# Attention over fields: V beside T in the same PSUM banks, on all four quarters of TensorE, with ScalarE's and GpSimd's work reordered

## The diff under test

- V's products were ten, five pairs of samples by two, on two quarters of the array (rows and columns of the same half). They now run over all four quarters: the pairs 0 to 2 read the upper half's rows, the pairs 3 and 4 the lower half's, from xbd or from the swapped copy xsw, with weights held for both halves. Their outputs lie behind and ahead of T's in T's two banks; T's second half moves to column 640. The freed bank makes a second one for the input's transposes.
- T's eviction waits for V as well. The exponential stands ahead of the two V evictions.
- The ten transposes of the input come in two lumps of five (before 4, 3, 3); the second stands behind V, and its eviction behind V's.
- The input's permutation (xint from xin) moves from ScalarE to GpSimd, behind the scatter of the output in step 1.

```diff
-XT_LUMPS = [(0, 4), (4, 3), (7, 3)]
+XT_LUMPS = [(0, 5), (5, 5)]
+V_PAIRS = [(0, 1, 2), (3, 4)]
+V0, T1 = 512 - 3 * E, 512 + 2 * E
...
+        ps_tv = ps_t2[:, :, :].rearrange("p a c -> p (a c)")
+        ps_xt = ps_t2[:, 2:4, :]
+        ps_v = ps_tv[:, V0:T1].rearrange("p (q e) -> p q e", e=E)
...
@@ GpSimd
+                    if u == 1 and "xt" in on:
+                        pool.wait_ge(S["x_in"], (t + 1) * 32)
+                        pool.sem_inc(S["pool_go"], 1)
+                        ge(pool, S["xt_mm"], t * 2)
+                        pool.sem_inc(S["pool_go"], 1)
+                        nc.gpsimd.tensor_copy(xint[0:NP, :, :, :].rearrange("p f s e -> p s f e"), xin[0:NP, :, :, :]
+                                              ).then_inc(S["xc_done"], 1)
...
@@ ScalarE
-                    if "xt" in on and u == 1:
-                        act.wait_ge(S["x_in"], (t + 1) * 32)
-                        ge(act, S["xt_mm"], t * 3)
-                        nc.scalar.activation(
-                            xint[0:NP, :, :, :].rearrange("p f s e -> p s f e"), xin[0:NP, :, :, :], ACT.Copy
-                        ).then_inc(S["xc_done"], 1)
...
                     if "xt" in on and u == 3:
                         x_out(t, 0, on)
-                    if "xt" in on and u == 4:
-                        x_out(t, 2, on)
                     if "front" in on:
                         c, b = chunk(t, u), BUF3[u]
                         act.wait_ge(S["t_mm"], c + 1)
+                        ge(act, S["v_mm"], c)
...
-                    if "xt" in on and u == 3:
-                        x_out(t, 1, on)
                     if lagged(on, u, 1):
                         c, b = chunk(t, u, 1), (u - 1) % U
+                        act.wait_ge(S["sub_done"], c + 1)
+                        nc.scalar.activation(e_sb[0:TOK, b, :, 0:F], e_sb[0:TOK, b, :, 0:F], ACT.Exp
+                                             ).then_inc(S["e_exp"], 1)
                         act.wait_ge(S["v_mm"], c + 1)
                         ge(act, S["av_mm"], c - 4)
                         for s in range(2):
...
                         last.then_inc(S["v_ev"], 1)
-                        act.wait_ge(S["sub_done"], c + 1)
-                        nc.scalar.activation(e_sb[0:TOK, b, :, 0:F], e_sb[0:TOK, b, :, 0:F], ACT.Exp
-                                             ).then_inc(S["e_exp"], 1)
+                    if "xt" in on and u == 3:
+                        x_out(t, 1, on)
...
@@ TensorE
-                    if "xt" in on and u == 3:
-                        x_turn(t, 1)
...
-                        for q in range(PC):
-                            for s in range(2):
-                                k = slice(s * E, (s + 1) * E)
-                                last = nc.tensor.matmul(ps_v[s * E:s * E + F, q * E:(q + 1) * E],
-                                                        xbd[k, b, q, s, :], wv[k, :], start=True, stop=True)
+                        for i in range(3):
+                            for r in range(2):
+                                for e in range(2):
+                                    if i < len(V_PAIRS[r]):
+                                        q, k = V_PAIRS[r][i], slice(r * E, (r + 1) * E)
+                                        xs = xbd[k, b, q, e, :] if r == e else xsw[k, b, q, :]
+                                        last = nc.tensor.matmul(ps_v[e * E:e * E + F, q, :], xs, wv[k, e, :],
+                                                                start=True, stop=True)
                         last.then_inc(S["v_mm"], 1)
+                    if "xt" in on and u == 3:
+                        x_turn(t, 1)
...
-                    if "xt" in on and u == 3:
-                        x_turn(t, 2)
```

More of the change, by code:

```diff
@@ L124, in sem @@
             return ctx.enter_context(nc.semaphore(name))
-        ps_s, ps_pt, ps_v, ps_y, ps_bk, ps_xt = (
+        ps_s, ps_pt, ps_y, ps_bk = (
             ctx.enter_context(nc.psum_tensor(n, [P, 512], F32))
-            for n in ("ps_s", "ps_pt", "ps_v", "ps_y", "ps_bk", "ps_xt"))
-        ps_t2 = ctx.enter_context(nc.psum_tensor("ps_t2", [P, 2, 512], F32))
+            for n in ("ps_s", "ps_pt", "ps_y", "ps_bk"))
+        ps_t2 = ctx.enter_context(nc.psum_tensor("ps_t2", [P, 4, 512], F32))
         ps_t = ps_t2[:, 0, :]
-        a_banks = [(ps_t2[:, 1, :], ps_xt), (ps_y, ps_bk)]
+        ps_tv = ps_t2[:, :, :].rearrange("p a c -> p (a c)")
+        ps_xt = ps_t2[:, 2:4, :]
+        ps_v = ps_tv[:, V0:T1].rearrange("p (q e) -> p q e", e=E)
+        a_banks = [(ps_xt[:, 0, :], ps_xt[:, 1, :]), (ps_y, ps_bk)]
         ident = sb("ident", [P, P])
         perm_id = sb("perm_id", [P, P])
-        wv = sb("wv", [P, E])
+        wv = sb("wv", [P, 2, E])
         a_tab = sb("a_tab", [P, D, H, E])
@@ L260, in _ @@
                     c0 = r * E + s * HD
-                    sp.dma_start(wv[s * E:(s + 1) * E, r * HD:(r + 1) * HD],
-                                 w_v[:, h * HD:(h + 1) * HD]).then_inc(S["wvr_in"], 16)
+                    for k in range(2):
+                        sp.dma_start(wv[k * E:(k + 1) * E, s, r * HD:(r + 1) * HD],
+                                     w_v[:, h * HD:(h + 1) * HD]).then_inc(S["wvr_in"], 16)
                     sp.dma_start(wres[s * E:(s + 1) * E, c0:c0 + HD],
@@ L303, in body @@
                     if "front" in on and u == 1:
-                        sp.wait_ge(S["xt_ev"], t // ITS * (ITS * 3))
+                        sp.wait_ge(S["xt_ev"], t // ITS * (ITS * 2))
                         sp.sem_inc(S["sp_go"], 1)
@@ L451, in body @@
                         affine(t - 12, 0)
-            over_blocks(pool, {"x0": (0, 1), "seventh": (6, 7), "x": (0, NI - 1), "front": FRONT,
+            over_blocks(pool, {"x0": (0, 1), "xt": XT, "seventh": (6, 7), "x": (0, NI - 1), "front": FRONT,
                         "lag": LAG, "ln": LN, "first ln": (12, 13), "out": OUT, "first out": (13, 14)}, body)
@@ L639, in _ @@
             act.wait_ge(S["act_c"], 2 + D)
-            act.wait_ge(S["wvr_in"], 8 * 16)
+            act.wait_ge(S["wvr_in"], 12 * 16)
             act.sem_inc(S["setup_act"], 1)
@@ L647, in x_out @@
                 f0, nf = XT_LUMPS[g]
-                act.wait_ge(S["xt_mm"], t * 3 + g + 1)
+                act.wait_ge(S["xt_mm"], t * 2 + g + 1)
                 if "lag" in on and g == 0:
@@ L654, in x_out @@
                         act.wait_ge(xb_in[b], (t - 5) * 64)
+                xv = ps_xt[:, :, :].rearrange("p a (f q) -> p q (a f)", f=4)
                 nc.scalar.activation(
                     xt[:, bass.ds(t // ITS % 2 * NP, NP), bass.ds(t % ITS * FI + f0, nf)],
-                    ps_xt[:, 0:nf * NP].rearrange("p (f q) -> p q f", f=nf), ACT.Copy).then_inc(S["xt_ev"], 1)
+                    xv[:, 0:NP, 0:nf], ACT.Copy).then_inc(S["xt_ev"], 1)
             def square(k, s):
@@ L710, in body @@
                         act.wait_ge(S["t_mm"], c + 1)
+                        ge(act, S["v_mm"], c)
                         ge(act, S["s_mm"], c - AGO3[u] + 1)
                         nc.scalar.activation(t_sb[:, b, :, :, :],
-                                             ps_t2[:, :, 0:HW_].rearrange("p r (q i) -> p q r i", q=PC),
+                                             ps_tv[:, 0:2 * T1].rearrange("p (r c) -> p r c", r=2)[:, :, 0:HW_].rearrange(
+                                                 "p r (q i) -> p q r i", q=PC),
                                              ACT.Copy).then_inc(S["t_ev"], 1)
-                    if "xt" in on and u == 3:
-                        x_out(t, 1, on)
                     if lagged(on, u, 1):
                         c, b = chunk(t, u, 1), (u - 1) % U
+                        act.wait_ge(S["sub_done"], c + 1)
+                        nc.scalar.activation(e_sb[0:TOK, b, :, 0:F], e_sb[0:TOK, b, :, 0:F], ACT.Exp
+                                             ).then_inc(S["e_exp"], 1)
                         act.wait_ge(S["v_mm"], c + 1)
@@ L723, in body @@
                             last = nc.scalar.activation(
-                                vbd[r, b, :, :, s, :],
-                                ps_v[r, 0:PC * E].rearrange("p (q h d) -> p q h d", q=PC, h=H), ACT.Copy)
+                                vbd[r, b, :, :, s, :], ps_v[r, :, :].rearrange("p q (h d) -> p q h d", h=H), ACT.Copy)
                         last.then_inc(S["v_ev"], 1)
-                        act.wait_ge(S["sub_done"], c + 1)
-                        nc.scalar.activation(e_sb[0:TOK, b, :, 0:F], e_sb[0:TOK, b, :, 0:F], ACT.Exp
-                                             ).then_inc(S["e_exp"], 1)
+                    if "xt" in on and u == 3:
+                        x_out(t, 1, on)
             over(act, {"first": (0, 1), "xt": XT, "front": FRONT, "seventh": (6, 7),
@@ L773, in x_turn @@
                 f0, nf = XT_LUMPS[g]
-                ge(pe, S["xt_ev"], t * 3 + g)
+                ge(pe, S["xt_ev"], t * 2 + g)
```

(6 more changed lines are left out.)

## The program it belongs to

```python
keys = jnp.einsum('bfe,eo->bfo', inputs, W_key)
values = jnp.einsum('bfe,eo->bfo', inputs, W_Value)
querys = jnp.einsum('bfe,beo->bfo', inputs, W_Query_domains[idx])
# two heads of 32
scores = jnp.einsum('bihd,bjhd->bhij', q, k) / np.sqrt(HD).astype(np.float32)
attn = jax.nn.softmax(scores, axis=-1)
out = jnp.einsum('bhij,bjhd->bihd', attn, v).reshape(b, f, e)
out = jax.nn.relu(out + jnp.einsum('bfe,eo->bfo', inputs, W_Res))
out = layernorm(out) * gamma + beta      # eps 1e-6
```

## The kernel as it stood

| what | value |
|---|---|
| median time | 8062.55 us |
| profiled execution, its own time | 8058.88 us |
| span of the profile | 8057.1 us |
| granted TensorE clock, mean | 0.98 |
| TensorE matmul busy | 7541.8 us (94%) |
| TensorE weight load busy | 6336.5 us (79%) |
| VectorE busy | 6243.0 us (77%) |
| ScalarE busy | 6194.4 us (77%) |
| GpSimd busy | 5754.3 us (71%) |

### Its profile

The page is one execution under the profiler, slowest core; times in us unless marked ns, Lnnn a source line. Parts: engine busy times, 40 slices in busy tenths (PEclk is TensorE's granted clock), DMA queues, the critical chain, the costliest instruction groups (busy, mean ns, idle before and its releaser), DMA issues.

```text
span 8057.1 us, 332122 instructions
## 1 busy us (share of the span) xinstructions
PE 7541.8 (94%) x114183; PEld 6336.5 (79%) x114183; DVE 6243.0 (77%) x10883; ACT 6194.4 (77%) x12559; POOL 5754.3 (71%) x6421
## 2 busy tenths in 40 slices
PE   5999999999999999999999999999999999999995
PEld 4888788788888888888888888888888888888884
DVE  5677777777777777777777777777777777777776
ACT  2787777777777777777777777777777777777774
POOL 1477777777777777777777777777777777777777
PEclk8999999999999999999999999999999999999997
DMA  2455555555555555555555555555555555555553
GB/s 49 123 152 150 147 148 151 149 148 153 148 151 150 149 147 149 154 147 148 151 152 147 152 148 151 146 153 148 150 151 149 148 150 150 151 145 154 150 139 97
DMA packets 2028855, 1166.77 MB, mean 145 GB/s; under 512 B 1607056, under 2 KB 1945112, under 8 KB 2028819
## 3 DMA queue, kind: packets, MB, share of 16 engines
q1 hardware_dynamic: 1921107, 742.45, 36.7%
q0 software_dynamic: 107712, 423.86, 16.6%
HBM read 220.91 MB, written 216.28 MB: 54 GB/s over the span
## 4 chain that ended last, share of the span: by engine, by line
POOL 43%; issue 40%; DVE 8%; PE 5%; POOLq 2%; DMA 1%; ACT 1%; SPq 0%; DVEq 0%; ACTq 0%
POOL n_sb L380 12%; POOL o_sb L384 12%; DVE n_sb L579 6%; POOL e_sb L397 5%; POOL out_y L409 5%; POOL xin L368 4%; POOL nw L442 1%; PE ps_s L819 1%; POOL rstd L449 1%; POOL nw L444 1%; PE ps_y L800 1%; POOL gb_sb L429 1%; PE ps_t L831 1%; POOL x_idx L361 1%; PE ps_v L840 1%
## 5 line engine op out<-in xcount | busy, mean ns | idle before, releaser
L397 POOL TENSOR_TENSOR e_sb<-e_sb,sm 100x500 f32<-100x500 f32 x1650 | 1906.1, 1155 | 1409.5 <-DVE sm L593 1393.2
L819 PE MATMUL ps_s<-xbd,t_sb 128*100 128x100 f32 x16500 | 1856.9, 260 | 185.4 <-DMA xsw<-xt 131.0
L819 PEld LDWEIGHTS ps_s<-xbd,t_sb 128*100 128x100 f32 x16500 | 1586.9, 168 | 291.6 <-issue 216.4
L712 ACT ACTIVATE t_sb<-ps_t 128x500 f32<-128x500 f32 x1650 | 964.3, 584 | 897.5 <-PE ps_t L831 897.5
L605 DVE TENSOR_REDUCE mx<-ps_s 100x10 f32<-100x500 f32 x1650 | 1110.6, 673 | 494.5 <-PE ps_s L819 473.2
L723 ACT ACTIVATE vbd<-ps_v 50x320 f32<-50x320 f32 x3300 | 1418.4, 430 | 38.7 <-PE ps_v L840 19.2
L590 DVE TENSOR_REDUCE sm<-e_sb 100x10 f32<-100x500 f32 x1650 | 1104.9, 670 | 391.0 <-ACT e_sb L728 351.2
L840 PEld LDWEIGHTS ps_v<-wv,xbd 64*50 64x50 f32 x33000 | 1183.1, 124 | 241.1 <-issue 12.4
L800 PE MATMUL ps_y<-pt_sb,vbd 114*64 114x50 f32 x33000 | 1306.5, 226 | 0.0
L800 PEld LDWEIGHTS ps_y<-pt_sb,vbd 114*64 114x64 f32 x33000 | 1097.7, 138 | 211.8 <-issue 3.7
L728 ACT ACTIVATE e_sb<-e_sb 100x500 f32<-100x500 f32 x1650 | 1027.4, 623 | 262.8 <-DVE e_sb L610 228.9
(11 more groups left out here) (109 smaller groups left out, 9956.1 us busy)
## 6 DMA issues: line engine op xcount, KB each, us to landing
yst<-yt SPq DMA_DIRECT2D x330, 625.0 KB
xbd<-xt SPq DMA_DIRECT2D x1320, 125.0 KB
xsw<-xt SPq DMA_DIRECT2D x1320, 125.0 KB
a_sb<-a_tab SPq DMA_DIRECT2D x1650, 64.0 KB, 3.7
xbd<-xt SPq DMA_DIRECT2D x660, 62.5 KB
xsw<-xt SPq DMA_DIRECT2D x660, 62.5 KB
xin<-in_x,x_idx POOLq DMA_INDIRECT x660, 4.0
out_y<-o_sb,o_idx POOLq DMA_INDIRECT x660
```

The lines of the kernel that those rows point to most:

```text
L397: nc.gpsimd.tensor_tensor(v, v, r, ALU.mult).then_inc(S["e_norm"], 1)
L819: last = nc.tensor.matmul(ps_s[0:TOK, q * TOK:(q + 1) * TOK], t_sb[:, BUF3[b], q, :, :].rearrange("p r i -> p (r i)"), xbd[:, b, q, :, :]. ...
```

## On the chip

Run time went up by 3.5%.

The changed kernel takes 8344.38 us (median of four runs, 8341.36 to 8348.86), the kernel before in the same comparison 8063.18 us: a ratio of 1.0348, 95% interval 1.033 to 1.0366. It is slower by 281 us, or 0.85 us in each of 330 turns. The profiled execution has a span of 8347.0 us at a mean granted clock of 0.966, where the kernel before had 8057.1 us at 0.98.

The account below looks back on a forecast made before the run. TensorE was taken to set the pace; 2.0 us off and about 1.6 back left 0.4 us in each of 330 turns, some 130 us, giving 7930 us, between 7660 and 8140.

Parts of the forecast that it names:

- TensorE sets the pace: Whole kernel before: TensorE busy for 94% of the span, standing still only for short waits between chunks.
- V at that rate would lose roughly 0.3 us: TensorE, V's weight loads: at the T matmuls' four-quarter loading rate, V saves roughly 0.3 us, 1.5 us in five steps.
- the second lump placed late should wait for nothing: Input transposes: the middle lump's wait of about 0.5 us for its predecessor's eviction disappears for the late second lump.
- the length of the loop: Light steps: scores, maximum, subtraction, exponential, V eviction and gaps take about 4.2 us; TensorE's own work about 3.7.
- a light step: Step without input or output transposes: grows by up to 1 us when VectorE first scales n_sb (1.64 us).
- 2.0 us off and about 1.6 back: Sum for a turn of five steps: savings 2.0 us, given back about 1.6, leaving 0.4 us gained.
- The way to the other side: Loop through exponential and V eviction binds three steps of five: 2.4 us a turn, near 8190 us; slower had 0.27.
- The permutation of the input: GpSimd, between two normalizations: 1280 elements estimated at 1.6 us; ScalarE loses its 1.27 us a turn.

## Looking back

### Why the prediction was wrong

Main cause: the wait of TensorE's scores matmuls for the V eviction of the chunk before. The change put that eviction on ScalarE behind the exponential, so behind the subtraction of the newest scores, and closed a loop from scores to scores through VectorE and ScalarE. Moving this wait from ahead of the first to ahead of the fifth of a chunk's scores products, and nothing else, took the kernel from 8344.38 to 7630.85 us; putting the exponential ahead of V alone into the kernel before raised that from 8061.48 to 8438.56 us. A turn below is the five steps of the pipeline; there are 330.

- The prediction began with "TensorE sets the pace". Right for the kernel before, where TensorE was busy for 94% of the span. It was no longer so after: 86%. The prediction's sum counted TensorE's savings in full in all five steps, though a saving there ends as a wait as soon as the loop is longer.
- Of V on all four quarters it said "V at that rate would lose roughly 0.3 us". The mechanism was right, the size smaller: 0.20 us (from the first T matmul to the next work 0.92 us instead of 1.12). The Trainium skill, "TensorEngine Tiling (Array Packing)", section Key Properties, says that different tiles can load weights and multiply in parallel; the trace agrees, four successive weight loads of V in the changed kernel, 0.13 us each, start within 0.07 us of each other (4013.59 to 4013.66). Its section PSUM Bottleneck says that after a fourfold speedup of TensorE by tiling the copies out of PSUM may become the bottleneck; here the speedup was far smaller, and it was the place of the V eviction behind the exponential that bound, not its length, which stayed at 0.86 us.
- The input's ten transposes now come in two lumps of five, the second behind V: "the second lump placed late should wait for nothing". Right: step 3, which held that wait, fell from 5.57 to 4.55 us, 1.0 us for this and V together.
- The step that failed is the length of the loop: scores, maximum, subtraction, exponential and V eviction were said to make "about 4.2 us". The loop was seen, with the right members, and its parts were added up as if VectorE took the maximum as soon as the scores were there. From scores to scores it took 4.45 us in step 1, and 5.27 and 5.32 us in steps 0 and 4, where VectorE's list has n_sb, the scaling of the layer norm's input, ahead of the maximum: the maximum began 2.36 us after the scores' start there, against 1.30 and 1.23 in steps 1 and 3. In the kernel before, the next scores had of this chain only the subtraction to wait for and began 0.52 to 2.92 us after it, so that this delay was mostly hidden. With the V eviction in the loop they begin no earlier than about 1.55 us after it, which hides nothing.
- Where VectorE first scales n_sb, "a light step", one without input or output transposes, was to grow "by up to 1 us". Right in size for one step (step 0 by 0.90), but step 4, which has output transposes and also n_sb, grew by 0.55 us. There the maximum began 2.36 us after the scores instead of 1.41. n_sb waits more for GpSimd's reciprocal root, 148.0 us in 203 waits where it was 40.1 us in 16, but that is a small part: with the permutation back on ScalarE alone it was 48.0 us in 16 again, and step 4 still took 5.16 us. The rest is read from the rows and not tested: step 3, ahead of it, became 1.0 us shorter, so VectorE gets to n_sb later against the scores, and n_sb, which now runs more beside GpSimd, takes 1.46 us on average instead of 1.21.
- The sum was "2.0 us off and about 1.6 back" a turn; what the 1.6 is added up from the prediction does not say. Moving the wait alone shows what the rest of the change is worth: 7630.85 us, 431 us below the kernel before, or 1.3 us a turn instead of the 2.0, net of what the permutation and T's later eviction still cost. The wait takes 714 us from that, or 2.2 us a turn instead of 1.6 together with everything else that was to be given back. The result is +0.85 where -0.4 was forecast. The way to the other side named in the prediction, the loop binding in three steps of five, is what happened: with the wait moved, steps 0, 4 and 1 became shorter by 0.92, 0.61 and 0.28 us, the other two by under 0.1. It was given 2.4 us a turn and 8190 us.
- The permutation of the input, which the change moved from ScalarE to GpSimd, was put at 1.6 us there; it takes 1.27, as on ScalarE. What was missed is its neighbour. VectorE's variance instruction, 20 elements long, went from 0.20 to 1.66 us, and held up what stands behind it in VectorE's list, up to the maximum of step 2. With the permutation back on ScalarE and the rest kept, the instruction took 0.20 us and the kernel 8157.85 us, 187 us less. With V evicted ahead of the exponential as well, the permutation's return brought only 49 us: the larger part of its price came through the loop. So the prices do not add up: with the wait alone moved and the permutation left on GpSimd the variance instruction took 0.22 us too.

### What to carry to other kernels

Before moving an instruction ahead of an eviction, follow who waits for the eviction's semaphore: if that is the producer of what the moved instruction consumes, the move closes a loop through every engine between, and its length is the full chain, with whatever stands ahead in each engine's list, not the sum of the parts. A wait in a producer's list should stand right ahead of the first instruction that needs it; here it stood at least four products too early, harmless in the kernel before, where V was evicted first, and worth 714 us afterwards. Moved, it left the new order 252 us faster than V evicted first (7630.85 against 7882.71 us). A saving on the busiest engine counts only up to the next longest loop.

### What the runs showed of the hardware that was not expected

A VectorE instruction of 20 elements lasted almost 2 us beside GpSimd. Rows of both engines from the timeline of the changed kernel (lvar is the layer norm's variance, out_y<-o_sb the scatter of the output, xint<-xin the permutation of the input):

```profile
4001.45 0.99 POOL L417 DMA_INDIRECT out_y<-o_sb,o_idx  x1 [0.30 <-issue]
4001.78 1.97 DVE L632 TENSOR_SCALAR lvar<-lsq 125x20 f32<-125x20 f32 x1
4002.43 1.28 POOL L427 COPY xint<-xin 125x1280 f32<-125x1280 f32 x1
```

It begins while GpSimd issues the second scatter and ends at 4003.75, 0.04 us after the permutation. In 28 of the 32 turns between 3000 and 3800 us it begins behind the start of that issue and ends 0.03 to 0.05 us after the permutation; in the other four it begins ahead of the issue and takes 0.18 us. The scatter's issue alone does not hold it: with the permutation on ScalarE it began inside such an issue as well and took 0.18 us, as these rows of that kernel's timeline show.

```profile
4007.36 0.99 POOL L417 DMA_INDIRECT out_y<-o_sb,o_idx  x1 [0.30 <-issue]
4007.69 0.18 DVE L624 TENSOR_SCALAR lvar<-lsq 125x20 f32<-125x20 f32 x1
```

With the permutation on GpSimd but V evicted first it took 0.22 us on average: in 30 of the 34 turns between 3000 and 3800 us it began some 0.1 us before the second scatter's issue and took 0.17 or 0.18 us, clear of the permutation. In the other four it began inside that issue with the permutation to follow: 0.23 or 0.24 us behind the issue's start it still took 0.17 or 0.18 us, in three turns, and 0.29 us behind it 2.01 us, in one. So it is a matter of which comes when. The Trainium skill, "SBUF — State Buffer", section Who interferes with whom, says that VectorE's tensor_scalar, which this instruction is, can take the port pair shared with GpSimd when its operands allow it, and that the one that comes first then holds it for a whole instruction while the other blocks. The end of the wait at the permutation's end agrees; that it begins 0.65 us ahead of the permutation's record is not explained by any run here.
